# Inverse softmax totals spread and turned by TensorE, with every engine's order made anew

**Profiler page.** The page is one execution under the profiler, slowest core; times in us unless marked ns, Lnnn a source line. Parts: engine busy times, 40 slices in busy tenths (PEclk is TensorE's granted clock), DMA queues, the critical chain, the costliest instruction groups (busy, mean ns, idle before and its releaser), DMA issues.

```text
span 239.5 us, 4754 instructions; the slowest of 8 cores (236.8 to 239.5 us)
## 1 busy us (share of the span) xinstructions
PE 213.1 (89%) x1467; PEld 167.0 (70%) x1467; DVE 172.6 (72%) x619; ACT 174.8 (73%) x476; POOL 49.4 (21%) x81
## 2 busy tenths in 40 slices
...
GB/s 123 289 313 254 4 2 3 0 3 3 0 0 3 0 3 3 0 0 0 0 0 3 0 0 4 0 1 3 0 3 1 4 0 0 3 0 3 3 66 110
DMA packets 5322, 7.21 MB, mean 30 GB/s; under 512 B 1201, under 2 KB 3761, under 8 KB 5042
## 3 DMA queue, kind: packets, MB, share of 16 engines
...
...
## 4 chain that ended last, share of the span: by engine, by line
PE 61%; ACT 18%; DVE 11%; issue 6%; DMA 2%; POOL 0%; POOLq 0%; ACTq 0%; SPq 0%; DVEq 0%
PE bank L1068 8%; ACT raw L1319 6%; PE bank L1043 4%; ACT gate L1085 3%; PE bank L666 3%; PE bank L702 3%; PE bank L1021 3%; PE bank L540 3%; PE bank L1023 3%; PE bank L1022 3%; ACT raw L1310 3%; DMA x<-in_xT_dram 2%; PE bank L675 2%; DVE mlp_st L292 2%; PE bank L1198 2%
## 5 line engine op out<-in xcount | busy, mean ns | idle before, releaser
L1085 ACT ACTIVATE gate<-bank,cols 128x512 f32<-128x512 f32 (+2 forms) x78 | 40.7, 563 | 13.6 <-PE bank L1068 11.0
L1476 POOL TENSOR_TENSOR tr_rstd<-tr_mv,half 128x4 f32<-128x4 f32 x12 | 12.2, 1023 | 130.9 <-DVE tr_mv L300 130.9
L1068 PE MATMUL bank<-state,raw 128*128 128x256 f32 (+2 forms) x96 | 28.3, 439 | 0.2
L1021 PE MATMUL bank<-token_high,W_high 128*128 128x256 f32 (+2 forms) x60 | 22.2, 370 | 1.8 <-ACT gate L1085 1.8
L1319 ACT ACTIVATE raw<-bank,tr_top 128x128 f32<-128x128 f32 x64 | 22.7, 411 | 0.0
L1068 PEld LDWEIGHTS bank<-state,raw 128*128 128x128 f32 x96 | 17.6, 190 | 6.9 <-issue 2.9
L1023 PE MATMUL bank<-token_low,W_high 128*128 128x256 f32 (+2 forms) x60 | 19.7, 328 | 0.0
L1022 PE MATMUL bank<-token_high,W_low 128*128 128x256 f32 (+2 forms) x60 | 19.6, 327 | 0.0
L1319 ACT ACTIVATION_READ_ACCUMULATOR raw<-bank,tr_top 128x1 f32 x64 | 16.1, 252 | 0.0
L1099 ACT ACTIVATE gate<-cell 128x512 f32<-128x512 f32 (+2 forms) x22 | 11.1, 510 | 6.0 <-DVE cell L1131 4.3
L832 POOL TENSOR_TENSOR rstd<-mv,half 128x4 f32<-128x4 f32 x8 | 8.2, 1026 | 30.7 <-DVE mv L300 26.6
...
## 6 DMA issues: line engine op xcount, KB each, us to landing
...
bg<-bpart SPq DMA_DIRECT2D x9, 0.5 KB, 1.7
```

What stands on the lines that cost most here:

```text
L1021: nc.tensor.matmul(bank(t, k, b, g), t["W_high"][:, q, g, :], high, start=True, stop=False)
L1068: nc.tensor.matmul(bank(t, k, b, g), t["raw"][:, 1, q * GATES + g, :], view(L["state"], k, b), start=False, stop=True) \
L1085: nc.scalar.activation(view(L["gate"][g], k, b), bank(t, k, b, g), ACT.Tanh if g == G else ACT.Sigmoid, bias=t["cols"][:, q * GATES + g:q ...
L1476: nc.gpsimd.tensor_tensor(rs[:, :], mv[:, 0, :, 1], t["half"][:, :], ALU.pow).then_inc(s["norms"][n]["rstd_ready"], 1)
```

**Old kernel.**

- median of 3 runs: 241.29 us (240.01 to 269.13)
- profiled execution, its own time: 241.3 us
- its span, slowest of 8 cores: 239.5 us (the others 236.8 to 237.7)
- TensorE matmuls busy: 213.1 us, 89% of the span
- ScalarE busy: 174.8 us, 73%
- VectorE busy: 172.6 us, 72%
- GpSimd busy: 49.4 us, 21%
- chain that ended last, by engine: PE 61%, ACT 18%, DVE 11%, issue 6%
- chain, its costliest lines: PE L1068 8%, ACT L1319 6%, PE L1043 4%
- transformer and what follows: from about 150 us to the end

**Task.**

```python
xp = jnp.einsum('mn,bnf->bmf', L_norm, x)
h = _layernorm(xp @ Wc + bc, g1, be1)
x1 = jax.nn.relu(h) + x
q, k, v = ...            # x1 @ Wq, x1 @ Wk, x1 @ Wv, in H = 4 heads of hd = 32
scores = jnp.einsum('bhnd,bhmd->bhnm', q, k) / np.sqrt(hd)
scores = jnp.where(adjacency > 0, scores, -1000000000.0)
attn = jax.nn.softmax(scores, axis=-1)
o = jnp.einsum('bhnm,bhmd->bhnd', attn, v)
x2 = _layernorm(x1 + o @ Wo + bo, g2, be2)
m = jax.nn.gelu(x2 @ W1 + b1, approximate=False) @ W2 + b2
return _layernorm(x2 + m, g3, be3)
```

**Modification.** GpSimd's step that spreads the inverses is gone, and with it the tile `inv_wide` and its semaphore. In place of the four transposes of a group TensorE runs sixteen products, one for each sample and head: the stationary operand is one column of inverses read 32 times with a step of zero, the moving one is the identity, and the output is the head's 32 partitions. Its step waits for the inverses themselves. The lists of all four engines are new from the first layer to the last. One counter is also split: the vector step of the setup now counts on `rows_ready`, where TensorE's `fuse_layer_1` waits for it, and GpSimd's `split_rows` no longer waits for that step. The transformer's part of the lists of TensorE and ScalarE, the whole of GpSimd's and the changed functions:

```diff
--- before.py
+++ after.py
 TENSOR = """
...
-    token_products:17 state_products:17 t_turn_h:1 token_products:19 t_spread:0 t_project:0 state_products:19
-    token_products:21 state_products:21 t_turn_x1:0 t_mask:0 t_mask:1 t_mask:2 t_mask:3 t_keys:0 t_queries:0
-    t_turn_h:2 t_scores:0 t_spread:1 t_project:1 t_values:0 t_fill:4 t_mask:4 t_fill:5 t_turn_h:3 t_turn_x1:1 t_mask:5
-    t_mask:6 t_mask:7 t_queries:1 t_spread:2 t_keys:1 t_project:2 t_turn_probs:0 t_values:1 t_turn_probs:1 t_scores:1
-    t_turn_probs:2 t_turn_probs:3 t_turn_inv:0 t_mix:0 t_turn_x1:2 t_fill:8 t_mask:8 t_spread:3 t_queries:2 t_out:0
-    t_keys:2 t_project:3 t_values:2 t_mask:9 t_mask:10 t_turn_probs:4 t_turn_probs:5 t_mask:11 t_turn_probs:6
-    t_turn_probs:7 t_turn_inv:1 t_scores:2 t_turn_x1:3 t_mix:1 t_queries:3 t_out:1 t_mask:12 t_mask:13 t_keys:3
-    t_mask:14 t_values:3 t_mask:15 t_turn_probs:8 t_turn_probs:9 t_turn_probs:10 t_turn_probs:11 m_turn:0 t_scores:3
-    t_turn_inv:2 t_mix:2 t_out:2 m_turn:1 m_fill:0 m_up:0 t_turn_probs:12 t_turn_probs:13 t_turn_probs:14
-    t_turn_probs:15 m_turn:2 t_turn_inv:3 m_up:1 t_mix:3 m_up:2 m_turn:3 t_out:3 m_down:0 m_turn:4 m_down:1 m_up:3
-    m_turn:5 m_down:2 m_down:3 m_up:4 m_up:5 m_turn:6 m_down:4 m_down:5 m_turn:7 m_up:6 m_up:7 m_down:6 m_down:7
...
+    state_products:17 t_turn_h:1 token_products:19 t_spread:0 t_project:0 state_products:19 token_products:21
+    state_products:21 t_turn_x1:0 t_mask:0 t_mask:3 t_mask:2 t_keys:0 t_queries:0 t_turn_h:2 t_mask:1 t_scores:0
+    t_spread:1 t_project:1 t_values:0 t_fill:4 t_fill:5 t_mask:4 t_turn_x1:1 t_turn_h:3 t_mask:5 t_mask:6 t_queries:1
+    t_spread:2 t_keys:1 t_project:2 t_values:1 t_turn_probs:0 t_turn_probs:1 t_mask:7 t_turn_probs:2 t_scores:1
+    t_turn_probs:3 t_turn_inv:0 t_turn_x1:2 t_mix:0 t_keys:2 t_queries:2 t_out:0 t_fill:8 t_spread:3 t_values:2
+    t_project:3 t_turn_probs:4 t_mask:11 t_turn_probs:5 t_mask:9 t_mask:8 t_mask:10 t_scores:2 t_turn_probs:6
+    t_turn_probs:7 t_turn_inv:1 t_mix:1 t_turn_x1:3 t_out:1 t_mask:13 t_queries:3 t_keys:3 t_values:3 t_mask:12
+    t_turn_probs:8 t_turn_probs:9 t_mask:15 t_turn_probs:10 t_turn_probs:11 m_turn:0 t_mask:14 t_scores:3 t_turn_inv:2
+    t_mix:2 t_turn_probs:12 m_turn:1 t_out:2 m_fill:0 t_turn_probs:13 t_turn_probs:14 m_up:0 t_turn_probs:15 m_turn:2
+    t_turn_inv:3 m_up:1 t_mix:3 m_turn:3 m_up:2 t_out:3 m_down:0 m_down:1 m_turn:4 m_up:3 m_turn:5 m_down:2 m_down:3
+    m_up:4 m_up:5 m_down:4 m_turn:6 m_down:5 m_turn:7 m_up:6 m_up:7 m_down:6 m_down:7
 """
 SCALAR = """
...
-    split_high:21 gates:19 tanh_cell:19 gates:21 t_copy_x1T:0 tanh_cell:21 t_copy_k:0 t_copy_q:0 t_copy_m1:1
-    t_exps:0 t_exps:1 t_exps:2 t_exps:3 t_copy_x1T:1 t_copy_q:1 t_copy_m1:2 t_copy_k:1 t_copy_v:0 t_copy_v:1
-    t_copy_pT:0 t_copy_pT:1 t_copy_pT:2 t_copy_pT:3 t_exps:4 t_copy_inv:0 t_copy_x1T:2 t_exps:5 t_exps:6 t_copy_m1:3
-    t_copy_q:2 t_exps:7 t_copy_k:2 t_copy_v:2 t_copy_pT:4 t_copy_pT:5 t_copy_pT:6 t_copy_pT:7 t_norm2:0 t_copy_inv:1
-    t_copy_x1T:3 t_exps:8 t_exps:9 t_exps:10 t_exps:11 t_copy_k:3 t_copy_q:3 t_copy_v:3 t_copy_pT:8 t_copy_pT:9
-    t_copy_pT:10 t_copy_pT:11 t_norm2:1 m_copy:0 t_copy_inv:2 t_exps:12 t_exps:13 t_exps:14 m_copy:1 t_exps:15
-    t_copy_pT:12 t_copy_pT:13 t_copy_pT:14 t_copy_pT:15 m_gelu:0 m_gelu:1 m_copy:2 t_copy_inv:3 t_norm2:2 m_gelu:2
...
+    t_copy_m1:0 tanh_cell:17 gates:19 tanh_cell:19 gates:21 t_copy_x1T:0 tanh_cell:21 t_copy_k:0 t_copy_q:0
+    t_copy_m1:1 t_exps:0 t_copy_v:0 t_exps:1 t_exps:2 t_copy_x1T:1 t_copy_q:1 t_copy_m1:2 t_exps:3 t_copy_k:1
+    t_copy_v:1 t_copy_pT:0 t_copy_pT:1 t_copy_pT:2 t_copy_pT:3 t_copy_inv:0 t_copy_x1T:2 t_exps:4 t_copy_k:2 t_exps:5
+    t_exps:6 t_copy_q:2 t_copy_m1:3 t_exps:7 t_norm2:0 t_copy_v:2 t_copy_pT:4 t_copy_pT:5 t_copy_pT:6 t_copy_pT:7
+    t_exps:8 t_copy_inv:1 t_exps:9 t_copy_x1T:3 t_exps:10 t_exps:11 t_copy_k:3 t_copy_v:3 t_copy_q:3 t_copy_pT:8
+    t_norm2:1 t_copy_pT:9 t_copy_pT:10 t_copy_pT:11 m_copy:0 t_exps:12 t_copy_inv:2 t_exps:13 t_exps:14 m_copy:1
+    t_exps:15 t_copy_pT:12 t_copy_pT:13 t_copy_pT:14 t_copy_pT:15 m_gelu:0 m_gelu:1 m_copy:2 t_copy_inv:3 t_norm2:2
+    m_gelu:2 m_gelu:3 m_gelu:4 m_gelu:5 m_copy:3 m_copy:4 m_gelu:6 m_gelu:7 m_copy:5 t_norm2:3 m_norm3:0 m_gelu:8
...
 GPSIMD = """
     constants:0 causal:0 root:0 split_rows:0 rstd:0 rstd:1 rstd:2 rstd:3 rstd:4 rstd:5 rstd:6 rstd:7 t_rstd0:0
-    m_skip:0 m_skip:1 t_rstd1:0 t_rstd0:1 t_rstd1:1 t_rstd0:2 t_spread_inv:0 t_rstd0:3 t_rstd1:2 t_rstd2:0
-    t_spread_inv:1 t_rstd1:3 t_rstd2:1 t_spread_inv:2 t_rstd2:2 t_spread_inv:3 m_skip:2 m_skip:3 m_skip:4 m_skip:5
-    m_skip:6 m_skip:7 t_rstd2:3 m_rstd3:0 m_rstd3:1 m_rstd3:2 m_rstd3:3 m_rstd4:0 m_rstd3:4 m_rstd3:5 m_rstd4:1
-    m_rstd4:2 m_rstd3:6 m_rstd3:7 m_rstd4:3 m_rstd4:4 m_rstd4:5 m_rstd4:6 m_rstd4:7
+    t_rstd0:1 t_rstd1:0 t_rstd1:1 t_rstd0:2 t_rstd0:3 m_skip:0 m_skip:1 t_rstd1:2 t_rstd2:0 t_rstd1:3 t_rstd2:1
+    t_rstd2:2 m_skip:2 m_skip:3 m_skip:4 m_skip:5 m_skip:6 t_rstd2:3 m_rstd3:0 m_rstd3:1 m_rstd3:2 m_rstd3:3 m_rstd3:4
+    m_rstd3:5 m_rstd4:0 m_rstd4:1 m_skip:7 m_rstd3:6 m_rstd4:2 m_rstd3:7 m_rstd4:3 m_rstd4:4 m_rstd4:5 m_rstd4:6
+    m_rstd4:7
 """
 
 
@@ -229,7 +228,7 @@
     tr = dict(
         res0=t["probT"][:, 0], m1=t["probT"][:, 1], hidden=t["res"][:, 0], x1T=t["res"][:, 1], qT=sb("qT", tile),
         kT=sb("kT", tile), val=sb("tr_val", ring), prob=prob, probT=probT,
-        invT=sb("invT", tile), inv_wide=sb("inv_wide", tile), mixedT=sb("mixedT", tile), res2=sb("res2", tile),
+        invT=sb("invT", tile), mixedT=sb("mixedT", tile), res2=sb("res2", tile),
         top=sb("tr_top", [P, HEADS, GROUP]), total=sb("tr_total", [P, HEADS, GROUP]), inv=sb("tr_inv", [P, HEADS, GROUP]),
         norms=[(sb(f"tr_st9_{n}", [P, 1, GROUP, 9]), sb(f"tr_mv_{n}", [P, 1, GROUP, 2]),
                 sb(f"tr_rstd_{n}", [P, GROUP]), sb(f"tr_shift_{n}", [P, GROUP])) for n in range(3)])
...
@@ -398,16 +397,16 @@
         pool.wait_ge(s["sum_copied"], 1)
         pool.wait_ge(s["rows_loaded"], 32)
         nc.gpsimd.tensor_tensor(t["brow"][:, 3, :], t["brow"][:, 3, :], t["brow"][:, 0, :], ALU.add).then_inc(s["row_step"], 1)
-        pool.wait_ge(s["row_step"], 2)
+        pool.wait_ge(s["row_step"], 1)
         nc.gpsimd.tensor_copy(t["bpart"][:, 0, :, :], t["brow"][:, 1:7, :]).then_inc(s["parts_ready"], 1)
         pool.wait_ge(s["parts_ready"], 1)
...
@@ -444,7 +443,7 @@
     def fuse_layer_1(_):
 
         pe.wait_ge(s["gat_loaded"], 16)
-        pe.wait_ge(s["row_step"], 1)
+        pe.wait_ge(s["rows_ready"], 2)
         for j in range(2):
             x = nc.tensor.matmul(b_rows[:, j, :], t["W1gT"], t["avec"][:, j, :], start=True, stop=True)
         x.then_inc(s["summed"], 1)
@@ -492,7 +491,7 @@
         vec.tensor_tensor(t["cols"][:, 0:16], t["cols"][:, 0:16], t["cols"][:, 20:36], ALU.add).then_inc(s["rows_ready"], 1)
         for j in range(2):
             x = vec.tensor_scalar(t["avec"][:, j, :], t["ones"][:, :], t["cols"][:, 18 + j:19 + j], None, ALU.mult)
-        x.then_inc(s["row_step"], 1)
+        x.then_inc(s["rows_ready"], 1)
 
     def masks(_):
         dve.wait_ge(s["ident_ready"], 2)
@@ -1283,10 +1282,13 @@
         x.then_inc(s["mix_done"], 1)
 
     def turn_inverse(g):
-        pe.wait_ge(s["inv_spread"], g + 1)
+        pe.wait_ge(s["inv_ready"], g + 1)
         pe.wait_ge(s["pT_copied"], g * HEADS + 3)
         for k in range(GROUP):
-            x = nc.tensor.transpose(b_invT[:, k, :], T["inv_wide"][:, k, :], t["ident"][:, :])
+            for h in range(HEADS):
+                rows = slice(h * HD, (h + 1) * HD)
+                x = nc.tensor.matmul(b_invT[rows, k, :], T["inv"][:, h, k:k + 1].broadcast_to([P, HD]), t["ident"][:, :],
+                                     start=True, stop=True)
         x.then_inc(s["inv_turned"], 1)
 
     def project_out(g):
@@ -1413,7 +1415,7 @@
 
     def invert(g):
         dve.wait_ge(s["probs_ready"], (g + 1) * HEADS)
-        after(dve, s["inv_spread"], g)
+        after(dve, s["inv_turned"], g)
         vec.reciprocal(T["inv"][:, :, :], T["total"][:, :, :]).then_inc(s["inv_ready"], 1)
 
     def weigh_mixed(g):
@@ -1484,15 +1486,7 @@
     def rstd_2(g):
         rstd(2, g)
 
-    def spread_inverse(g):
-
-        pool.wait_ge(s["inv_ready"], g + 1)
-        after(pool, s["inv_turned"], g)
-        nc.gpsimd.tensor_copy(T["inv_wide"][:, :, :].rearrange("p k (h d) -> p k h d", h=HEADS),
-                              T["inv"][:, :, :].rearrange("p h k -> p k h").unsqueeze(3).broadcast_to([P, GROUP, HEADS, HD])) \
-            .then_inc(s["inv_spread"], 1)
-
-    return dict(t_rstd0=rstd_0, t_rstd1=rstd_1, t_rstd2=rstd_2, t_spread_inv=spread_inverse)
+    return dict(t_rstd0=rstd_0, t_rstd1=rstd_1, t_rstd2=rstd_2)
```

More of the change, by code:

```diff
@@ L79 @@
 TENSOR = """
[L80 to L94, removed]
@@ L105 @@
-    m_turn:5 m_down:2 m_down:3 m_up:4 m_up:5 m_turn:6 m_down:4 m_down:5 m_turn:7 m_up:6 m_up:7 m_down:6 m_down:7
```

(107 more changed lines are left out.)

6 lines of the change are left out of this document (3 added, 3 removed).

**Outcome.** New time over old: 0.9943, so faster.

The changed kernel takes 238.35 us (median) against 239.91 us for the kernel before, measured side by side: ratio 0.9943, with a 95% interval from 0.9922 to 0.9964. That is faster by 0.6%, about 1.4 us, clear of the noise and far from 2%.

What follows compares the result with a forecast made beforehand. The prediction took the transformer stage as bound by nearly full TensorE up to 186 us, then by ScalarE setting the pace. Base 241.3, plus 0.7 for products, minus 0.5 for new orders, gave 241.5 us, range 237.5 to 245.

Steps and rivals of the forecast that it cites:

- GpSimd's spreading is not waited for: Transformer stage: TensorE hardly waits for GpSimd's four copies of 0.61 us, so removing them alone gives about nothing.
- Sixteen products cost 0.38 us a group more than four transposes: Turning inverses on TensorE: sixteen products take 1.01 us like the mixing products, four transposes 0.63 us.
- Of the 1.5 us in all, 0.4 to 1.0 us reaches the end: Added TensorE work in four groups: first and last on TensorE's chain, middle two mostly where ScalarE is.
- The new orders give 0.5 us: Engine lists: reordering gains about 0.5 us, several us of spread either way; the end's path goes by ScalarE's exponentials and TensorE.
- The base of the sum: Whole kernel before the change: 241.3 us, to which the forecast added 0.7 and from which it took 0.5.
- The strongest way to the other side: New orders close the last 22 us' gaps and the copy's wait: 5 us off, 236.3 us; over 2% faster given 0.13.

**Why the prediction missed.**

The forecast was 241.5 us, 0.2 us above the kernel before, with a range from 237.5 to 245. The measured 238.35 us lies in the range, and that is luck of a wide range: the kernel became faster by 0.6% (ratio 0.9943, interval 0.9922 to 0.9964), where a time hardly changed, if anything longer, was forecast.

The main cause of the gain is the new order of the stages ahead of the transformer, in which TensorE, the engine that limits them, waits less. With the new lists up to 133 us and the split counter of the setup, and with the old lists and the old turning of the inverses behind, the kernel took 237.75 us against 240.31, ratio 0.9892; with the old lists up to there and the whole rest of the change it took 242.45 us against 240.31. Between the first turn of the graph attention and the first turn of the transformer the median core takes 107.32 us where it took 108.83, and in a middle core TensorE's idle time in it falls from 1.88 to 1.09 us. The split counter has no part in that stretch: with the old lists it takes 108.83 us with the counter split and 108.84 without. The wait of 0.9 us for ScalarE's LSTM gates is the largest that disappeared. Which of the many steps that changed place brings how much stays open. Behind that stretch the changed kernel loses 0.3 us again (103.74 us against 103.44 to the end).

Step by step:

- GpSimd's spreading is not waited for, so its removal gives about nothing. This held: the first turn of inverses waits 0.34 us for the same ScalarE copy with and without it.
- Sixteen products cost 0.38 us a group more than four transposes. The mechanism held, and the size was slightly low: for the first group, 1.08 us against 0.63 on the same core number of the two kernels, 0.45 us more. The estimate had taken 1.01 us, the mixing products' piece in the chain of waits, where their whole busy time is 1.08. The Trainium skill, "TensorEngine Tiling (Array Packing)", section "Key Properties", says that different tiles can load weights and multiply in parallel. The trace agrees: the records of four products for the four heads' columns start within about 20 ns of one another, and the next four about 110 ns later, which is the distance between two full-width transposes.
- Of the 1.5 us in all, 0.4 to 1.0 us reaches the end. The total held: with the old lists and nothing but the products the kernel took 240.57 us against 239.74, 0.8 us more, ratio 1.0043. Where it arises was not as said, namely at the first and the last group: the chain of waits of the kernel before holds only the first group's turn, the last one, at 207.9 us, runs beside ScalarE's work, and of 1.05 us in the traces only 0.20 arises behind the last exponential, where the last group is turned. Under the new lists the products cost less: 103.74 us against 103.36 from the transformer's first turn to the end, 0.4 us.
- The new orders give 0.5 us, as the path goes by ScalarE's exponentials and TensorE, neither of which loses work. This is the step that failed. All new lists with the old turning took 237.70 us against 240.31, 2.6 us less, and 1.8 us less by the median core's span in the traces (235.51 against 237.34). The argument looked only at the stages where the inverses are, though the lists change from the first layer on. In those the path is TensorE's, with 1.9 us of idle time to be had between 25 and 134 us, and a reordering needs no work removed to take that. In the very stages that it looked at the new lists give next to nothing with the old turning (103.36 us from the transformer's first turn to the end with the new lists, 103.44 with the old ones) and 0.8 us with the products (103.72 against 104.49); so the 0.5 us was of the right size there, and what it left at nothing was the 1.5 us ahead of it.
- The base of the sum was the profiled execution's 241.3 us, while the median of 17 executions of the kernel before is 239.91. That moved the number by 1.4 us and hid that the forecast ratio, 1.001, was off.
- The strongest way to the other side was that the last 22 us close their gaps. They did not: from the last product of the closing network to the end it takes 13.78 us where it took 13.30. The gain came from the other end of the kernel.

One part of the change went unpriced. GpSimd's `split_rows` no longer waits for VectorE's two small products of the setup (`avec`). With the old vector list this makes the pair run beside GpSimd's subtraction and last 1.86 us in place of 0.48: old lists with products took 243.23 us against 240.31 with the counter split, and 240.57 against 239.74 without. In the new list the pair stands earlier, before GpSimd's copy and subtraction have begun, and takes 0.46 us. The collision isn't gone for all that: in the trace of the changed kernel VectorE's `power<-sym,stat,ident` takes 1.2 to 1.8 us beside the same subtraction on five of the eight cores, and 0.35 us on the other three and on all cores of the kernel before; on core 6 TensorE waits 0.8 us for it. Its line in the timeline of core 4 before, and of core 6 after with GpSimd's and TensorE's:

```profile
11.92 0.35 DVE L486 SCALAR_TENSOR_TENSOR power<-sym,stat,ident 128x128 f32<-128x128 f32 x1
```

```profile
14.23 1.81 DVE L485 SCALAR_TENSOR_TENSOR power<-sym,stat,ident 128x128 f32<-128x128 f32 x1
14.25 1.63 POOL L403 TENSOR_TENSOR bres<-brow,bpart 1x768 f32<-1x768 f32 x1
...
16.10 0.49 PE L539 MATMUL bank<-power 128*128 128x128 f32 x2 [0.78 <-DVE power L485]
```

What the split counter gives or costs under the new lists was not run by itself.
